# Conv's block transposed by VectorE blocks and an HBM scratch tensor, and the second extension issued behind the last query tile

## The diff under test

The convolution's block is transposed in 32x32 blocks on VectorE (`turn_conv`), written to an HBM scratch tensor (`spill_conv`) and read back by four loads (`move_conv`). The channel maximum and the subtraction read that tile, with a reduction over two axes, and TensorE's transposes are left out in all steps but the first sequence's. The order of work changes on every engine: the convolution's channel shift stands between the third and the fourth score shift, its exponential behind the fourth probability tile, its softmax ahead of the feed-forward's additions, and the second extension on TensorE behind all four query tiles. The embedding's channel softmax moves ahead of it.

`AX_XY`, the tiles `conv_blk` and `conv_t`, the tensor `conv_dram` and three semaphores are declared as their counterparts for x are.

```diff
...
                 for m in range(NT):
                     sp.dma_start(x_t[m * BLK:(m + 1) * BLK, :, :],
                                  x_dram[:, m, :].rearrange("(i p) t -> p i t", i=NT)).then_inc(x_moved, 16)
+
+            def spill_conv(g):
+                sp.wait_ge(conv_turned, g)
+                settle()
+                sp.dma_start(conv_dram[:, :, :], conv_blk[:, :, :]).then_inc(conv_spilled, 16)
+
+            def move_conv(g):
+                sp.wait_ge(conv_spilled, 16 * g)
+                settle()
+
+                sp.wait_ge(softpos_step[1], SOFTPOS_STEPS * g - 3)
+                settle()
+                for m in range(NT):
+                    sp.dma_start(conv_t[m * BLK:(m + 1) * BLK, :, :],
+                                 conv_dram[:, m, :].rearrange("(i p) t -> p i t", i=NT)).then_inc(conv_moved, 16)
 
             def turn_sel(i, w):
                 sp.wait_ge(sel_high[w], i + 1)
...
 
             def step(b, p, S=True, G=True, TW=True, FR=True):
                 g, e = b + 2, b + 3
-                if S:
-                    for j in range(NT):
-                        turn_p(b, j)
+                if TW:
+                    spill_conv(g)
+                if S:
+                    turn_p(b, 0)
+                if TW:
+                    move_conv(g)
+                if S:
+                    turn_p(b, 1)
+                    turn_p(b, 2)
+                    turn_p(b, 3)
                 if FR:
                     spill_x(e)
                 if TW:
...
                     p_rest(b, 0)
                     p_rest(b, 1)
                     p_rest(b, 2)
-                if TW:
-                    sel_rest(g, 1)
-                if S:
-                    p_rest(b, 3)
                 if FR:
                     sel_rest(e, 0)
+                if S:
+                    p_rest(b, 3)
+                if TW:
+                    sel_rest(g, 1)
                 if more:
                     gather(e + 1)
                 if QV:
...
 
             def conv_transpose(g, p):
                 pe.wait_ge(h_conv_ready, g + 1)
-                if not early(g, 1):
-                    pe.wait_ge(softpos_step[1], SOFTPOS_STEPS * g - 3)
                 for c in range(NT):
                     last = nc.tensor.transpose(fr[1][:, half(c)], h[p][:, CONV_BLK, half(c)], ident[:, :])
                 last.then_inc(conv_t_ready, 1)
...
                     scores(b, p, 1)
                 if TW:
                     extension(g, 0)
-                    conv_transpose(g, p)
                 if S:
                     scores(b, p, 2)
                     scores(b, p, 3)
...
                     if G:
                         pe.wait_ge(y_ready, 4 * b - 2)
                     queries(f, o, 2)
-                if TW:
-                    extension(g, 1)
-                if QV:
                     if G:
                         pe.wait_ge(y_ready, 4 * b - 1)
                     queries(f, o, 3)
+                if TW:
+                    extension(g, 1)
                 if S:
                     if G:
                         pe.wait_ge(y_ready, 4 * b)
...
                     prob_half(b, 1)
                 if TW:
                     store_ext(g, p, 0)
-                    channel_exp(g, 1)
                 if S:
                     score_exp(b, 2)
                     prob_half(b, 2)
-                if TW:
-                    sel_half(g, 1)
+                if FR:
+                    sel_half(e, 0)
                 if S:
                     score_exp(b, 3)
                     prob_half(b, 3)
-                if FR:
-                    sel_half(e, 0)
+                if TW:
+                    channel_exp(g, 1)
+                    sel_half(g, 1)
                 if QV:
                     query_half(f, 0)
                     query_half(f, 1)
                     query_half(f, 2)
+                    query_half(f, 3)
                 if TW:
                     store_ext(g, p, 1)
                     ln1_guess(g)
-                if QV:
-                    query_half(f, 3)
-                if TW:
                     for j in range(NT):
                         ln1_normalise(g, p, j)
                     n_half(g, 0)
...
                                     xe[:, :, :].rearrange("p j (m a) -> p j m a", m=NT).bitcast(U32)
                                     ).then_inc(x_turned, 1)
 
+            def turn_conv(g, p):
+                if not early(g, 2):
+                    dve.wait_ge(conv_spilled, 16 * g - 16)
+                nc.vector.transpose(conv_blk[:, :, :].rearrange("p m (c b) -> p c m b", c=NT).bitcast(U32),
+                                    h[p][:, CONV_BLK, :].rearrange("p (c m a) -> p c m a", c=NT, m=NT).bitcast(U32)
+                                    ).then_inc(conv_turned, 1)
+
             def channel_shift(i, w):
                 at = SOFTPOS_STEPS * i
                 if w == 0:
                     dve.wait_ge(xe_ready, i + 1)
                     src = xe[:, :, :]
-                else:
+                elif early(i, 1):
                     dve.wait_ge(conv_t_ready, i + 1)
                     src = fr[1][:, :].rearrange("p (c k) -> p c k", c=NT)
-                nc.vector.reduce_max(ch_max[:, w, :], src, AX_X).then_inc(softpos_step[w], 1)
+                else:
+                    dve.wait_ge(conv_moved, 64 * i)
+                    src = conv_t[:, :, :].rearrange("p i (c b) -> p c i b", c=NT)
+                nc.vector.tensor_reduce(ch_max[:, w, :], src, AX_XY if len(src.shape) == 4 else AX_X, ALU.max
+                                        ).then_inc(softpos_step[w], 1)
                 dve.wait_ge(softpos_step[w], at + 1)
                 if not early(i, 1):
 
                     dve.wait_ge(sel_split[w], i)
-                nc.vector.tensor_tensor(out=chan[w][:, :, :], in0=src,
-                                        in1=ch_max[:, w, :].unsqueeze(2).to_broadcast([P, NT, P]),
-                                        op=ALU.subtract).then_inc(softpos_step[w], 1)
+                if len(src.shape) == 4:
+                    nc.vector.tensor_tensor(out=chan[w][:, :, :].rearrange("p c (i b) -> p c i b", i=NT), in0=src,
+                                            in1=ch_max[:, w, :].unsqueeze(2).unsqueeze(3
+                                                                                       ).to_broadcast([P, NT, NT, BLK]),
+                                            op=ALU.subtract).then_inc(softpos_step[w], 1)
+                else:
+                    nc.vector.tensor_tensor(out=chan[w][:, :, :], in0=src,
+                                            in1=ch_max[:, w, :].unsqueeze(2).to_broadcast([P, NT, P]),
+                                            op=ALU.subtract).then_inc(softpos_step[w], 1)
 
             def channel_softmax(i, w):
                 at = SOFTPOS_STEPS * i
...
 
             def step(b, p, S=True, G=True, QV=True, TW=True, FR=True):
                 f, g, e, o = b + 1, b + 2, b + 3, 1 - p
+                if TW:
+                    dve.wait_ge(h_conv_ready, g + 1)
+                    turn_conv(g, p)
                 if FR:
                     embed(e)
-                if TW:
-                    dve.wait_ge(h_conv_ready, g + 1)
+                if S:
+                    score_shift(b, 0)
+                if TW:
                     ln1_stats(p, X_BLK)
                     ln1_stats(p, CONV_BLK)
-                if S:
-                    score_shift(b, 0)
                 if FR:
                     channel_shift(e, 0)
                     turn_x(e)
                 if S:
                     score_shift(b, 1)
                 if TW:
-                    channel_shift(g, 1)
                     dve.wait_ge(h_ext_ready, 2 * g + 1)
                     ln1_stats(p, XEXT_BLK)
-                if S:
-                    score_shift(b, 2)
-                if TW:
-                    channel_softmax(g, 1)
-                if S:
-                    score_shift(b, 3)
                 if FR:
                     channel_softmax(e, 0)
+                if S:
+                    score_shift(b, 2)
+                if TW:
+                    channel_shift(g, 1)
+                if S:
+                    score_shift(b, 3)
+                if TW:
+                    channel_softmax(g, 1)
                 if G:
                     for j in range(NT):
                         add_ffn(b - 1, o, j)
                 if QV:
                     for j in range(NT):
                         query_row_term(f, j)
-                    for j in range(NT - 1):
+                    for j in range(NT):
                         query_rest(f, j)
                 if TW:
                     dve.wait_ge(h_ext_ready, 2 * g + 2)
                     ln1_stats(p, CEXT_BLK)
                     ln1_finish_stats(g)
                     ln1_scale(g)
-                if QV:
-                    query_rest(f, NT - 1)
                 if S:
```

(24 more changed lines are left out.)

## The computation

```python
def softpos_axis1(x, spos):
    m = x[:, :n_subpos, :]
    sel = softmax(m, axis=1)                   # over the 128 channels
    ext = einsum('bjt,jk->bkt', sel, spos)
    return concatenate([x, ext], axis=1)

x  = emb_table[sequences] * sqrt(128) + positions     # transposed to (b, channel, t)
xc = causal_conv(x, conv_w) + conv_b                  # 3 taps, 128 channels
h  = concatenate([softpos_axis1(x, spos0), softpos_axis1(xc, spos1)], axis=1)   # 4 blocks of 128 rows
h  = h + attention(layernorm(h))
h  = h + layernorm(h) @ ternary(w_ffn).T + b_ffn
```

## Baseline

| | |
|---|---|
| time before, median of 3 | 1768.45 us (1764.58 to 1768.49) |
| profiled execution's own time | 1770.05 us |
| its span | 1768.3 us |
| TensorE busy | 1724.7 us (98%) |
| VectorE, ScalarE, GpSimd busy | 70%, 52%, 55% |
| mean granted clock | 0.987 of full speed |

### Profiler output for the unedited kernel

The page is one execution under the profiler, slowest core; times in us unless marked ns, Lnnn a source line. Parts: engine busy times, 40 slices in busy tenths (PEclk is TensorE's granted clock), DMA queues, the critical chain, the costliest instruction groups (busy, mean ns, idle before and its releaser), DMA issues.

```text
span 1768.3 us, 28691 instructions
## 1 busy us (share of the span) xinstructions
PE 1724.7 (98%) x7898; PEld 787.9 (45%) x7898; DVE 1237.2 (70%) x2940; ACT 913.2 (52%) x1771; POOL 981.3 (55%) x874
## 2 busy tenths in 40 slices
PE   7889999999999999999999999999999999999996
PEld 3334444444444444444444444444444444444442
DVE  4767667777776777767777777777777677776553
ACT  2345555455555545555554565555455454545532
POOL 3345556556565655656565555655555556555532
PEclk8889999999999999999999999999999999999998
DMA  6233544454344444444444444444534444544423
GB/s 193 66 71 78 114 105 112 105 119 100 84 117 105 111 106 113 93 99 116 104 110 113 93 102 107 112 104 110 121 78 109 107 110 104 117 102 90 90 65 91
DMA packets 537061, 183.17 MB, mean 104 GB/s; under 512 B 494656, under 2 KB 511552, under 8 KB 537024
## 3 DMA queue, kind: packets, MB, share of 16 engines
q1 hardware_dynamic: 532928, 174.34, 42.7%
q0 software_dynamic: 4096, 8.40, 2.1%
HBM read 23.21 MB, written 41.94 MB: 37 GB/s over the span
## 4 chain that ended last, share of the span: by engine, by line
PE 80%; DVE 7%; ACT 4%; issue 4%; DMA 2%; SPq 2%; POOL 0%; DVEq 0%; ACTq 0%; POOLq 0%
PE mm L515 21%; PE mm L516 21%; PE mm L517 21%; PE mm L582 5%; PE mm L583 5%; ACT w_sb L796 1%; DMA sel_t_lo<-sel_n_lo 1%; PE fr L525 1%; PE fr L526 1%; PE fr L527 1%; PE mm L598 1%; PE fr L539 1%; DVE stats L994 1%; DVE s_max L1044 1%; PE fr L540 1%
## 5 line engine op out<-in xcount | busy, mean ns | idle before, releaser
L438 POOL TENSOR_TENSOR n_lo<-w_sb,n_hi 128x512 f16<-128x512 f32 x128 | 148.4, 1159 | 247.1 <-ACT n_hi L803 246.8
L431 POOL TENSOR_TENSOR w_sb<-w_sb 128x512 f16<-128x512 f32 x128 | 152.0, 1187 | 192.1 <-ACT w_sb L825 192.0
L807 ACT ACTIVATE q_hi<-mm,q_bias 128x512 f16<-128x512 f32 x128 | 87.9, 687 | 248.6 <-PE mm L517 248.6
L582 PE MATMUL mm<-tern,n2t_hi 128*128 128x512 f16 x512 | 195.5, 382 | 10.9 <-DMA n2t_lo<-n_lo 10.9
L515 PE MATMUL mm<-nt_hi,m_hi 128*128 128x512 f16 x512 | 195.9, 383 | 6.5 <-DMA nt_lo<-n_lo 3.8
L515 PE MATMUL mm<-vo_hi,nt_hi 128*128 128x512 f16 x512 | 195.3, 381 | 6.5 <-DVE q_lo L1030 6.5
L516 PE MATMUL mm<-nt_lo,m_hi 128*128 128x512 f16 x512 | 195.9, 383 | 0.0
L517 PE MATMUL mm<-nt_hi,m_lo 128*128 128x512 f16 x512 | 195.8, 382 | 0.0
L583 PE MATMUL mm<-tern,n2t_lo 128*128 128x512 f16 x512 | 195.5, 382 | 0.0
L516 PE MATMUL mm<-vo_lo,nt_hi 128*128 128x512 f16 x512 | 195.2, 381 | 0.0
L517 PE MATMUL mm<-vo_hi,nt_lo 128*128 128x512 f16 x512 | 195.1, 381 | 0.0
(11 more groups left out here) (129 smaller groups left out, 3382.9 us busy)
## 6 DMA issues: line engine op xcount, KB each, us to landing
out_h<-res SPq DMA_DIRECT2D x64, 256.0 KB, 2.7
out_h<-w_sb SPq DMA_DIRECT2D x64, 256.0 KB, 2.6
x_turn<-x_blk SPq DMA_DIRECT2D x32, 256.0 KB, 2.2
x_t<-x_turn SPq DMA_DIRECT2D x128, 64.0 KB, 2.8
w_sb<-in_w_qkv SPq DMA_DIRECT2D x8, 256.0 KB, 4.6
gathered_sb<-in_emb,idx POOLq DMA_INDIRECT x128
nt_hi<-n_hi SPq DMA_TRANSPOSE x128, 2.3
nt_lo<-n_lo SPq DMA_TRANSPOSE x128, 2.3
```

What stands on the lines that cost most here:

```text
L431: nc.gpsimd.tensor_tensor(out=p_lo[:, j, :], in0=prob[:, j, :], in1=p_hi[:, j, :], op=ALU.subtract).then_inc(p_split, 1)
L438: nc.gpsimd.tensor_tensor(out=n2_lo[:, j, :], in0=n2[:, j, :], in1=n2_hi[:, j, :], op=ALU.subtract).then_inc(n2_split, 1)
L582: nc.tensor.matmul(dst[:, :], n2t_hi[:, c, half(j)], tern[:, c, :], start=(c == 0), stop=False)
L807: nc.scalar.activation(q_hi[:, j, :], mm[QUERY_BANK[j]][:, :], ACT.Identity, bias=q_bias[:, j:j + 1]).then_inc(q_high, 1)
```

## Measured

Change in run time: +8.2%.

The kernel after took 1912.05 us, median of four runs (1907.36 to 1917.42), against 1768.32 us before: a ratio of 1.0819 with a 95% interval of 1.0787 to 1.0852, 144 us slower. The profiled execution took 1917.42 us, with a span of 1915.6 us.

The account below looks back on a forecast made before the run. TensorE, busy 98% of the span, was taken to set the time. A wait of 1.7 us a step less 0.44 for the transposes, 1.26 x 29 steps, made it 37 us slower: 1805 us, range 1757 to 1850.

Parts of the forecast that it names:

- Direction: Whole kernel: slower, since the order behind the four transposes costs more than they save; slower 0.73, faster 0.19, within 0.3% 0.08.
- the 37 us forecast: Net cost over the run: a wait of 1.7 us a step less 0.44, 1.26 x 29 steps.
- The transposes' saving: TensorE's chain: four transposes of 0.44 us a step, out of 31 steps, save at most 13.6 us.
- The sum of the addition's path: VectorE ahead of query tile 1: 799.74 + 3.1 = 802.8 undelayed, all the slack; 804.3 to 805.8 with the fourth shift delayed.
- The wait of 1.7 us a step: TensorE ahead of query tile 1, waiting for the first feed-forward addition: 1.7 us a step.
- The block's loads as what delays the fourth score shift: VectorE: loads, 2.8 us from issue to landing, hold maximum and subtraction until 798.5 to 800, the fourth shift behind them.
- The landing at 796 to 797: The turned block's four loads, after the previous step's transposes and the first probability tile's two, land at about 796 to 797.
- The late extension's cost: Second extension 2.6 us later, and the layernorm's transposes with it: the block's loads land 1 to 2 us later.
- The strongest way to the other side: Block lands before the third score shift ends, VectorE's shift fits its wait: 13.6 us stay, about 1756 us; faster 0.19.

## Review

### Why the prediction had the direction right, and the mechanism and the size wrong

**Main cause.** The change made the kernel 144 us slower (1768.3 to 1912.05 us) because the second extension, issued one query tile later, together with the rest of the change brings the first layernorm's scale (four VectorE instructions on 128x4 numbers, 0.16 us each) into GpSimd's four additions of the attention bias in nearly every step. There such an instruction takes about 1.2 us: 95 of the 128 took over 0.5 us, all 95 began while one of the additions ran, and each ended 0.02 to 0.03 us after one of them had ended. With GpSimd alone held back until the scale was made, and all else of the change kept, the kernel took 1821.29 us: 91 of the 144 us gone.

**The way from there to the time.** The scale took 4.4 us, against 0.75 with GpSimd held back, and the layernorm and the value remainders, which stand behind it in VectorE's order, came later, and with them the head of the next step on VectorE. The third score tile's shift ended 21.3 us into a step where it had ended at 14.3 in the kernel before, and the last feed-forward tile on TensorE waited for its exponential 28 times, 87.5 us in all. In one step the granted clock fell to 1.2 GHz after a wait of 3.5 us, with matmuls 0.425 us apart in place of 0.215, for about 3.4 us. With GpSimd held back, the span was 95.8 us shorter: 61.1 us less idle time of TensorE and 34.7 us less busy time.

**The rest of the 144 us**, by undoing one part after the other. From 1821.29 us, the kernel with the extension put ahead of query tile 3 again (which ends the meeting with GpSimd as well, the scale at 0.75 us) took 1803.61 us: 18 us for the later extension itself, and for holding GpSimd if that costs anything. With the embedding's channel softmax put behind the fourth score shift as well it took 1769.24 us: 34 us for VectorE's new order, in which that softmax held back the shift of score tile 2. TensorE waited 15.5 us for the second extension's transposes and 19.4 us ahead of query tile 1 before this softmax was put back, and 5.2 and 5.5 us then. What is left, the block's way through VectorE and HBM, is under 1 us, ratio 1.0003 (0.9991 to 1.0015). The shares hold in this order of undoing. The late extension alone in the kernel before cost 4 us (1772.85 us), since TensorE had 2.6 us of slack there ahead of query tile 0 (the fourth exponential done 17.7 us into a step, the tile's start at 20.3) and most of the delay of 2.4 us went into it: a step took 0.5 us longer, 12 us over 27 steps, and the start of the run gave 10 us back. It also left the scale at 2.7 us in the mean (2.5 before): the scale took over 2.5 us in 13 of 24 steps only.

**Why they meet.** The traces show how near the two stand, in means of 24 steps. With the whole change but the extension, which stood ahead of query tile 3 as before, the scale began 32.6 us into a step and the additions at 34.7, so the scale was through first. With the extension late as well the scale began at 39.5 and the additions at 39.3. In the kernel before they began at 31.5 and 32.0, the additions behind the scale in one step and ahead of it in the next. GpSimd's additions are released by the landing of the output's stores; why those land when they do stays open.

**Direction: right, in part by luck.** The prediction said that the new order behind the four transposes costs more than they save. With the meeting taken away the rest of the change still cost 52 us (1821.29 against 1769.69 us), near the 37 us forecast, but 91 of the 144 us came from a meeting that the prediction did not have.

**The transposes' saving, at most 31 x 0.44 = 13.6 us: a bound that was not reached.** With the late extension and the softmax put back a step took 51.82 us in place of 52.13, 0.31 us less, and the whole time did not change. The first steps gave some of it back: the fifth began 4.7 us later.

**The sum of the addition's path: right in size by luck, and not what the time waited for.** The prediction put the end of the first feed-forward addition, behind the fourth probability tile and the convolution's channel softmax, at 802.8 in a step that began at 780.1, 22.7 us into it, if nothing was delayed. In the kernel with both parts put back it ended at 22.60 us. Two differences cancel there: the fourth probability tile's half ended 19.05 us into a step where the prediction had 19.64, and the path behind it took 3.55 us in place of 3.1. The wait of 1.7 us a step that the prediction placed ahead of query tile 1 was not there in the kernel after: it made at most 6.4 us in the whole run, as TensorE had waited before, at the last feed-forward tile. With GpSimd held back it did show, with 20.2 us in 30 waits, 0.7 us each.

**The block's loads as what delays the fourth score shift: wrong.** In the kernel after, VectorE waited for them twice, 3.7 us in all; one load landed 1.9 us after its issue (the median) where the prediction took 2.8 from the loads of x, and VectorE itself came later than the loads: the last landed 18.7 us into a step and VectorE took the block at 21.3. The landing at 796 to 797, 15.9 to 16.9 us into the step, does not follow from the terms given for it either: 788.57 for the queue, two transposes of 1.2 and 2.8 make 793.8. With both parts put back the last load landed 14.7 us into a step and VectorE took the block at 15.1, so there the loads were in time by 0.4 us.

**The late extension's cost, 1 to 2 us on the landing of the block's loads through the queue of transposes: the step that failed.** The late extension costs through VectorE and ScalarE: it brings the scale into GpSimd's additions, 4.4 us in place of 0.75, and taking that away alone gave 91 us back. The last value remainder ended 7.84 us into the next step in place of 3.98. The rows for it stood in the trace of the kernel before, where the four scale instructions took 0.75 us in one step and some 4 us in the next. Nor did the prediction have a term for the embedding's softmax ahead of score tile 2, or for the clock that falls when TensorE waits.

**The strongest way to the other side: its condition came in, its result did not.** The condition that the block lands before the third score shift ends held in nearly all steps, and the time was 1912 us and not 1756. It bore on the wrong wait. With 1757 to 1850 us the range allowed for more of the same wait, not for another mechanism.

### What to carry to other kernels

An instruction of a few hundred numbers can cost as much as one of 64 thousand if it meets another engine's work: when an order changes, look at what runs beside its short links, and compare one instruction's least and median time, not only its mean. Slack that swallows most of a delay once (0.5 us a step were left of 2.4 for the late extension alone) is used up by the next change; parts that cost 4 and 35 us alone cost 144 us together. And a wait of 3.5 us costs more than itself where TensorE's clock falls after it: here 34.7 us of busy time came on top of 61.1 us of idle time.

### What was not expected of the hardware

- VectorE's `scalar_tensor_tensor` on 128x4 numbers, both inputs in SBUF, took 0.16 us alone and 1.18 to 1.27 us while GpSimd added two tiles of 128x512 (about 1.24 us each). Of 128 in the kernel after 95 took over 0.5 us, and one of the attention bias's additions ran beside each of them; with GpSimd held back none of 128 took over 0.17 us. GpSimd's own four took 4.94 us beside them and 4.98 us undisturbed. The Trainium skill, "SBUF — State Buffer", section "Who interferes with whom", states that a VectorE instruction with two SBUF inputs contends with a GpSimd instruction that reads SBUF, and that one with at most one SBUF input, outside VectorE's 2-port modes, does not. The trace agrees: 1.2 us for the scale, 0.17 us for the reciprocal beside the same additions.
- Two larger VectorE instructions with both inputs in SBUF, on 128x512 numbers, also took longer in the kernel after, with GpSimd at work beside nearly all of them: the embedding's sum 1.21 us in place of 0.69 in the mean, the subtraction in its channel softmax 1.58 in place of 1.02. With both parts put back they took 1.08 and 1.57 us, and the time was that of the kernel before.
- In one step of the kernel after, the granted clock did not fall at once when TensorE resumed after a wait of 3.5 us: matmuls ran 0.215 us apart for the first microsecond, then 0.425 us apart from 862.0 to 865.4.
